# Four heads of the adapter's value product at once in fp32, and every second fp16 copy of the probabilities on ScalarE

## The chip, the cores and the metric

One core of a Trainium2 chip runs the whole program. The metric is the device time in microseconds; the kernel before has a median of 1369.17 us in three runs (1368.82 to 1372.97). The engines are named as the profile names them: PE (TensorE, with PEld for its weight loads), DVE (VectorE), ACT (ScalarE), POOL (GpSimd) and SP (SyncE, whose queue issues DMAs).

## What is computed

The program is a stack of eight blocks on x, 4 sequences of 256 tokens with 256 features. The change lies in the fifth (number 4 counted from 0), an attention with 32 heads of 8 features and an adapter of 256 tokens (`ctx_2048`), whose values are scaled by tanh of a gate for each head:

```python
def _L2_xattn_ref(hidden_states, attention_mask, adapter, Wq, Wk, Wv, Wo, gate):
    ...
    q = q * cos + _rotate_half(q) * sin
    k = k * cos + _rotate_half(k) * sin
    scores = jnp.einsum('bhqd,bhkd->bhqk', q, k) * inv_sqrt_d
    scores = scores + attention_mask
    scores = jnp.maximum(scores, jnp.finfo(scores.dtype).min)
    w = jax.nn.softmax(scores.astype(jnp.float32), axis=-1).astype(q.dtype)
    attn_output = jnp.einsum('bhqk,bhkd->bhqd', w, v)
    ...
    a_scores = jnp.einsum('bhqd,bhkd->bhqk', q, a_k) * inv_sqrt_d
    a_scores = jnp.tanh(gate) * jax.nn.softmax(a_scores.astype(jnp.float32), axis=-1).astype(q.dtype)
    attn_output = attn_output + jnp.einsum('bhqk,bhkd->bhqd', a_scores, a_v)
    attn_output = attn_output.transpose(0, 2, 1, 3).reshape(bsz, q_len, hid)
    return attn_output @ Wo
```

## The kernel before

Each engine has its own instruction stream, written out in program order, and semaphores tie the streams together. Nothing reorders the work but the code itself; the lags below (`VALUE_LAG`, `ADAPTER_LAG` and so on) say how many units later a step stands on its engine.

The attention (`attention4` on each engine) goes over 8 groups of 4 heads, and in a group over 16 units, 128 in all. A **unit** is one tile of 128 queries and one pair of heads. An **adapter step** k, 128 too, is one head of one sequence with all its 256 queries; four steps (`m`, 32 of them) are the four heads of a sequence.

For unit n:

- PE (`scores`, L1557) makes the scores against the own keys and against the adapter's keys, 32 rows by 256 columns each; the latter are only there for the maximum.
- DVE (`maxima`, L2646 and twice L2652) takes the two maxima of the adapter's scores, adds the mask and takes the maxima of the own ones. `chain` counts units that are done.
- ACT makes the negated maximum (L1939) of the next unit and the exponentials (L1951, two of 128x256, fp32) into one of three buffers `p4`.
- The probabilities are split into two fp16 parts in one of four buffers `p4_hl` (`c_hi`, `c_lo`): the high part is a copy, which POOL makes (`low_part`, L985), in every fourth unit ACT (`act_casts`, L1960); the low part is POOL's subtraction (L987). Either copy waits until the transpose out of that buffer, four units earlier, has landed (`land4`).
- SP transposes both parts with one DMA into one of six buffers `p4_t` (L668), five units ahead of their use.
- PE (`values`, L1082, 12 matmuls with 9 moving columns) multiplies the transposed probabilities by the values, high and low, with a column of ones that gives the sum.

For adapter step k, seven units later:

- PE (`adapter_score`, L1607, two matmuls) makes the scores with keys on the partitions, 128x512, in PSUM bank 4 or 5, so that no transpose is needed. They stand among the matmuls of the unit's scores: the one after the third, the other after the fourth.
- ACT (`adapter_exponential`): where k % 4 is 3 (`whole`), one exponential to fp32 (L1926); otherwise one to fp16 (L1932) and one to fp32 in place in PSUM (L1933).
- DVE (`adapter_low`, L2683, `LOW_LAG` 9) subtracts the two in the three split steps.
- PE (`adapter_values`, `ADAPTER_VALUE_LAG` 10): in the split steps 12 fp16 matmuls (L1082), otherwise 4 fp32 matmuls (L1627), all with the probabilities as weights, 128x128, and 9 moving columns.

POOL also stages queries and keys for the next groups (L935 to L955: queries at units 2 and 3 of a group, the rotated keys at 8 and 9, the adapter's keys at 12 and 13) and puts the maxima into the staged queries once in four units (L999 to L1003). L949, a clearing of 128x64, stands once in a group, in unit 2. SP turns the staged tiles (three of 128x1024 a group in units 1, 3 and 5, L646, and four small ones, L655). `normalise` on DVE (L2671 to L2674) divides by the sums, twice a group. After the last unit POOL goes on to the weights of block 5, which it splits into `w_hi` and `w_lo` (L775 to L779), four blocks ahead of PE.

## Time and profile before

| | |
|---|---|
| median of three runs | 1369.17 us (1368.82 to 1372.97) |
| the profiled execution: span | 1367.2 us |
| PE, DVE, ACT, POOL busy in the span | 1083.8, 1081.2, 760.6, 740.3 us |
| first and last unit's exponentials | 776.2 and 1063.7 us |
| output projection's first transposes on PE | 1080.1 us |

The span is the profiled execution's own time from its first to its last instruction; the median is of other executions, 2.0 us above it. The attention takes some 300 us of it, and the rest of the program isn't touched but for what is said on block 5. Of an operation that is followed at once by another, the time until the next one's start is what it costs its engine; its own duration is longer, since the engines overlap ends and starts.

### The profile page before, as it was taken

To read this page: it belongs to the slowest core of one execution; us is meant where nothing else is said; L and a number is where in the kernel's file an instruction comes from. 1 tells how busy PE (TensorE), PEld (TensorE's weight loads), DVE (VectorE), ACT (ScalarE), POOL (GpSimd) and SP (SyncE) were. 2 spreads that over 40 slices of the span, in tenths; PEclk is the share of its full clock that TensorE was granted. 3 is DMA by queue.
4 is the path that set the end of the run, shared out by engine and by line. 5 is a ranking of instruction groups with operands and counts; after the bars stand their busy time and mean duration, and the time that the engine had idled before them with its cause. 6 is when DMAs were issued, how large, how long until landed. Compare 5 with 4: busy or idle time off the path is not lost.

```text
span 1367.2 us, 30738 instructions
## 1 busy us (share of the span) xinstructions
PE 1083.8 (79%) x11431; PEld 709.4 (52%) x11431; DVE 1081.2 (79%) x2447; ACT 760.6 (56%) x1506; POOL 740.3 (54%) x831
## 2 busy tenths in 40 slices
PE   5830799971699889658998558878888899996998
PEld 3520699951333223537876425555555655653565
DVE  7889577666999999688985798888889576669784
ACT  4437333331698898324443369989999442334432
POOL 5797677755101500023343379889888738671361
PEclk9955899995655555769999855555555599997999
DMA  9952355542499999327962258899899411110000
GB/s 354 404 223 89 101 129 124 130 132 66 73 183 170 175 187 179 87 55 192 227 199 83 56 102 147 156 150 152 147 150 150 89 43 47 59 47 23 24 24 31
DMA packets 401923, 176.33 MB, mean 129 GB/s; under 512 B 364912, under 2 KB 383600, under 8 KB 399344
## 3 DMA queue, kind: packets, MB, share of 16 engines
q1 hardware_dynamic: 395680, 158.80, 51.1%
q0 software_dynamic: 4800, 13.11, 3.3%
q10 hardware_dynamic: 1296, 2.48, 0.6%
q8 instruction: 90, 1.47, 0.5%
q14 instruction: 57, 0.47, 0.1%
HBM read 63.04 MB, written 22.81 MB: 63 GB/s over the span
## 4 chain that ended last, share of the span: by engine, by line
PE 39%; DVE 30%; POOL 9%; ACT 7%; DMA 7%; issue 6%; SPq 2%; ACTq 0%; POOLq 0%; DVEq 0%
PE s_all L1082 24%; DVE small L2572 8%; PE bank L1082 4%; POOL ffbuf L855 2%; PE s_all L1492 2%; POOL c_hi L987 2%; DVE small L2575 2%; DMA xt_hi<-c_lo 2%; PE s_all L1089 2%; PE s_all L1300 1%; POOL c_lo L987 1%; POOL c_hi L985 1%; PE bank L1300 1%; PE bank L1627 1%; ACT arena L1742 1%
## 5 line engine op out<-in xcount | busy, mean ns | idle before, releaser
L1082 PE MATMUL s_all<-xt_hi,arena 128*96 128x128 f16 (+2 forms) x1448 | 201.2, 276 | 11.3 <-DVE xt_lo L2070 5.4
L1889 ACT ACTIVATE arena<-s_all,small 128x1024 int16<-128x1024 f32 x128 | 154.1, 1204 | 19.6 <-DVE small L2575 10.1
L2572 DVE TENSOR_REDUCE small<-s_all 128x1 f32<-128x1024 f32 x128 | 155.5, 1215 | 7.3 <-PE s_all L1492 7.3
L1492 PE MATMUL s_all<-arena 32*128 32x512 f16 x256 | 130.2, 611 | 9.4 <-ACT arena L1889 4.5
L1082 PEld LDWEIGHTS s_all<-xt_hi,arena 128*128 128x128 f16 (+1 forms) x1448 | 104.5, 106 | 61.7 <-DVE xt_lo L2070 6.1
L880 POOL DMA_INDIRECT arena<-rows,slot_misc x24 | 26.2, 1093 | 184.3 <-DVE slot_misc L2216 172.0
L1089 PE MATMUL s_all<-zeros 128*128 128x512 f16 x124 | 40.1, 490 | 105.4 <-DVE moments L2055 57.1
L775 POOL TENSOR_TENSOR arena<-arena,ws_col 128x768 f16<-128x768 f32 (+1 forms) x36 | 50.4, 1399 | 134.7 <-PE bank L1082 120.1
L1082 PEld LDWEIGHTS bank<-arena 128*128 128x128 f16 x2088 | 100.3, 105 | 38.6 <-issue 14.7
L1082 PE MATMUL bank<-arena 128*128 128x9 f16 (+1 forms) x2088 | 114.5, 191 | 7.2 <-DVE arena L2420 3.3
L1557 PE MATMUL s_all<-arena 32*128 32x256 f16 x512 | 91.6, 399 | 35.7 <-DVE small L2652 32.5
L1951 ACT ACTIVATE arena<-ffbuf,small 128x256 f32<-128x256 f32 x256 | 115.7, 507 | 0.2
L1082 PE MATMUL s_all<-arena 128*96 128x96 f16 (+4 forms) x1260 | 103.7, 248 | 7.4 <-DMA arena<-xt_hi 3.7
L1082 PEld LDWEIGHTS s_all<-arena 128*96 128x96 f16 (+4 forms) x1260 | 84.7, 115 | 29.2 <-issue 10.7
L2420 DVE TENSOR_TENSOR arena<-ffbuf,arena 128x512 f16<-128x512 f32 x72 | 74.9, 1041 | 29.8 <-ACT arena L1781 29.6
L2652 DVE CUSTOM_DVE_ANT_0 ffbuf<-s_all,ffbuf 128x256 f32<-128x256 f32 x256 | 97.0, 416 | 0.0
L1607 PE MATMUL s_all<-arena 32*128 32x256 f16 x256 | 77.3, 403 | 23.6 <-DVE arena L2683 19.0
L2683 DVE TENSOR_TENSOR arena<-s_all,arena 128x512 f16<-128x512 f32 x96 | 66.2, 689 | 35.5 <-ACT s_all L1933 35.5
L1774 ACT ACTIVATE ffbuf<-s_all 128x512 f32<-128x512 f32 x72 | 42.7, 592 | 89.2 <-PE s_all L1082 89.2
L1082 PE MATMUL s_all<-xt_lo,arena 128*128 128x512 f16 (+2 forms) x472 | 89.7, 306 | 1.1 <-issue 0.8
L2414 DVE SCALAR_TENSOR_TENSOR ffbuf<-s_all,ffbuf 128x512 f32<-128x512 f32 x72 | 49.5, 688 | 51.8 <-ACT ffbuf L1774 51.6
L1781 ACT ACTIVATE arena<-ffbuf 128x512 f16<-128x512 f32 x72 | 45.3, 629 | 81.1 <-DVE ffbuf L2414 81.1
(403 smaller groups left out, 2821.2 us busy)
## 6 DMA issues: line engine op xcount, KB each, us to landing
arena<-in_w_pairs SPq DMA_DIRECT2D x16, 1024.0 KB, 9.9
arena<-in_w_experts SPq DMA_DIRECT2D x48, 320.0 KB, 4.5
arena<-in_w_blocks SPq DMA_DIRECT2D x36, 384.0 KB, 3.0
slots<-zeros SPq DMA_DIRECT2D x1, 8064.0 KB, 31.6
outs<-xn SPq DMA_DIRECT2D x63, 128.0 KB, 2.0
arena<-in_w_attn SPq DMA_DIRECT2D x4, 512.0 KB, 10.1
arena<-arena SPq DMA_TRANSPOSE x122, 2.8
x<-in_x_in SPq DMA_DIRECT2D x2, 512.0 KB, 4.5
```

Of the source, the lines that this page charges most:

```text
L775: nc.gpsimd.tensor_tensor(hi, w, ws_col[:, 0:1].broadcast_to([P, used]), ALU.mult).then_inc(s_g, 1)
L1082: m = nc.tensor.matmul(outp, lhs, rhs, start=(first and n == 0), stop=(last and n == len(steps) - 1), skip_group_check=True)
L1089: nc.tensor.matmul(bank[3][:, :], zeros16[:, 0:P], zeros16[:, :], start=True, stop=True, skip_group_check=True)
L1492: m = nc.tensor.matmul(bank[2 * (n % S2_BUFS) + h][:, :], turned[s][0][r:r + 32, i * P:(i + 1) * P], turned[s][1][r:r + 32, h * HALF:(h + ...
L1557: return nc.tensor.matmul(bank[2 * (n % 2) + h][:, a_ * S:(a_ + 1) * S], q_t[r:r + 32, i * P:(i + 1) * P], (k_t, ak_t)[a_][r:r + 32, b * S ...
L1607: return nc.tensor.matmul(bank[4 + k % 2][:, kt * S:(kt + 1) * S], turned[s][2][r:r + 32, j * P:(j + 1) * P], q2_t[m % 2][r:r + 32, :], st ...
L1889: nc.scalar.activation(p2[n % P2_BUFS], s2[n % S2_BUFS], ACT.Exp, bias=small[:, 1, s * L2_UNITS + v:s * L2_UNITS + v + 1], scale=scale_g[s ...
L1951: m = nc.scalar.activation(p4[n % P4_BUFS][:, h, :], masked[:, n % 2, h, :], ACT.Exp, bias=small[:, 1, c:c + 1], scale=1.0)
L2420: nc.vector.tensor_tensor(hid_lo[:, h, :], hid[:, h, :], hid_hi[:, h, :], ALU.subtract).then_inc(s_hl, 1)
L2572: nc.vector.tensor_reduce(small[:, 0, c:c + 1], s2[(g * L2_UNITS + v) % S2_BUFS], AX.X, ALU.max).then_inc(G[2, "chain"], 1)
L2652: m = nc.vector.tensor_tensor_reduce(out=masked[:, n % 2, h, :], in0=bank[2 * (n % 2) + h][:, 0:S], in1=mask_sb[:, b, q, :], scale=1.0, sc ...
L2683: nc.vector.tensor_tensor(hl[:, HALF:2 * HALF], bank[4 + k % 2][:, :], hl[:, 0:HALF], ALU.subtract).then_inc(a4_alo, 1)
```

## The change

1. **The adapter's values** are kept whole in fp32 for all heads (`av_w`), in two places. POOL's preparation is two multiplications by the gate in place of one, a copy, a cast and a subtraction.
2. **The adapter's probabilities** are fp32 in all steps, one exponential each, in 8 buffers (`pa_t`, `PA_BUFS` 2 to 8). Five of these lie in `cwt`, `hid_hi`, `hid_lo` and `w_hi`, two new tiles `ot4` in `w_lo`. `adapter_low` is gone.
3. **The value product** is made for four heads in one go (`adapter_values(m)`, 11 units behind): values as weights (128 rows, 9 columns), probabilities moving (256 columns, fp32), 8 matmuls, and the head's output on the partitions from 32 x head. It goes to bank 4 or 5, whichever is free, so the scores' banks now alternate over five uses, not four (`score_bank`, `turned_bank`).
4. **DVE** copies these 128x256 out of PSUM (`evict_adapter`, in unit 4m + 13, behind the unit's maxima).
5. **PE** turns them back with two fp32 matmuls against columns of the identity, 36 wide (`turn_adapter`, 14 units behind). `normalise` waits for these.
6. **Waits of the adapter's score** of step k: where k % 4 is 1, for the exponential of step k - 1; where it is 2, for the eviction; otherwise for the exponential of k - 2. Before, it was step k - 2 in all cases.
7. **POOL** starts block 5 only when the last of the 32 products is turned.
8. **ACT** makes the fp16 copy of the probabilities in every second unit (`n % 2 == 1`).

```diff
-PA_BUFS = 2
-AHL_BUFS = 4
+PA_BUFS = 8
...
-LOW_LAG = 9
-ADAPTER_VALUE_LAG = 10
+ADAPTER_VALUE_LAG = 11
+EVICT_LAG = 13
+SELECT_LAG = 14
...
+        def score_bank(k):
+
+            return bank[4 + (k + max(k - 1, 0) // HPG) % 2]
+
+        def turned_bank(m):
+
+            return bank[4 + ((HPG + 1) * (m + 1)) % 2]
...
         def act_casts(n):
 
-            return n % 4 == 3
...
+            return n % 2 == 1
...
                     if act_casts(n):
-                        pool.wait_ge(a4_hia, n // 4 + 1)
+                        pool.wait_ge(a4_hia, n // 2 + 1)
                     else:
                         nc.gpsimd.tensor_copy(hl[:, 0:HALF], p).then_inc(a4_hi, 1)
-                        pool.wait_ge(a4_hi, n + 1 - n // 4)
+                        pool.wait_ge(a4_hi, n // 2 + 1)
...
                 if l == 5:
                     pool.wait_ge(ex_y, TILES1 + QUADS * CHUNKS)
+                    pool.wait_ge(a4_apv, L4_ALL // HPG)
...
-                    if kt == 0 and k > 1 and whole(k - 2):
-                        pe.wait_ge(a4_aexp, n_whole(k - 2) + 1)
+                    if kt == 0 and k > 2 and k % HPG == 2:
+                        pe.wait_ge(a4_oe, k // HPG)
+                    elif kt == 0 and k > 2 and k % HPG == 1:
+                        pe.wait_ge(a4_aexp, k)
                     elif kt == 0 and k > 1:
-                        pe.wait_ge(a4_alo, n_split(k - 2) + 1)
+                        pe.wait_ge(a4_aexp, k - 1)
...
+                    pe.wait_ge(a4_aexp, m * HPG + HPG)
+                    for kt in range(2):
+                        for head in range(HPG):
+                            k = m * HPG + ADAPTER_HEADS.index(head)
+                            mm = nc.tensor.matmul(turned_bank(m)[32 * head:32 * head + VC, 0:S],
+                                                  adapter_v(2 * b + kt, g * HPG + head),
+                                                  pa_t[k % PA_BUFS][:, kt * S:(kt + 1) * S], start=(kt == 0),
+                                                  stop=(kt == 1), skip_group_check=True)
+                    mm.then_inc(a4_ot, 1)
+
+                def turn_adapter(m):
+
+                    b = m % B
+                    pe.wait_ge(a4_oe, m + 1)
+                    for qt in range(2):
                         i = 2 * b + qt
...
+                        mm = nc.tensor.matmul(bank[6 + b // 2][:, c:c + HPG * VC], ot4[m % 2][:, qt * P:(qt + 1) * P], pick_heads,
+                                              start=True, stop=True, skip_group_check=True)
+                    mm.then_inc(a4_apv, 1)
...
+                    if k >= PA_BUFS:
+                        act.wait_ge(a4_ot, (k - PA_BUFS) // HPG + 1)
+                    nc.scalar.activation(pa_t[k % PA_BUFS], score_bank(k)[:, :], ACT.Exp, scale=1.0 / KS
+                                         ).then_inc(a4_aexp, 1)
...
+                def evict_adapter(m):
+
+                    dve.wait_ge(a4_ot, m + 1)
+                    if m > 1:
+                        dve.wait_ge(a4_apv, m - 1)
+                    nc.vector.tensor_copy(ot4[m % 2], turned_bank(m)[:, 0:S]).then_inc(a4_oe, 1)
```

PE, in the steady part of the attention, some two units of before. L1557 and L1607 are the unit's and the adapter's scores; L1082 with 9 columns are value products, 12 to a unit and 12 to a split adapter step (24 where both read the same), and L1627 is the fp32 product, in two halves with the next unit's own products between them.

```order
L1627 MATMUL bank<-arena 128x9 x2
L1557 MATMUL s_all<-arena 128x256 x3
L1607 MATMUL s_all<-arena 128x256
L1557 MATMUL s_all<-arena 128x256
L1607 MATMUL s_all<-arena 128x256
L1082 MATMUL bank<-arena,xt_lo 128x9 x12
L1627 MATMUL bank<-arena 128x9 x2
L1082 MATMUL bank<-arena 128x9 x12
L1557 MATMUL s_all<-arena 128x256 x3
L1607 MATMUL s_all<-arena 128x256
L1557 MATMUL s_all<-arena 128x256
```

The same engine after. L1549 and L1601 are the scores, L1074 the unit's value products, L1613 the new product of four heads and L1626 the turning back of an earlier one.

```order
L1074 MATMUL bank<-arena,xt_lo 128x9 x12
L1626 MATMUL bank<-ident,arena 128x36 x2
L1549 MATMUL s_all<-arena 128x256 x3
L1601 MATMUL s_all<-arena 128x256
L1549 MATMUL s_all<-arena 128x256
L1601 MATMUL s_all<-arena 128x256
L1074 MATMUL bank<-arena 128x9 x12
L1613 MATMUL s_all<-arena 9x256 x8
L1549 MATMUL s_all<-arena 128x256 x3
```

The adapter's products of four units stand in one block behind one unit's own products, and the next unit's scores behind the block; the other three units have none.

ACT before, two units: L1951 the exponentials, L1939 the next negated maximum, L1960 the fp16 copy, L1926, L1932 and L1933 the adapter's exponentials.

```order
L1951 ACTIVATE arena<-ffbuf,small 128x256 x2
L1939 ACTIVATE small<-small,ln_ps 128x2
L1926 ACTIVATE arena<-s_all 128x512
L1951 ACTIVATE arena<-ffbuf,small 128x256 x2
L1939 ACTIVATE small<-small,ln_ps 128x2
L1960 ACTIVATE c_lo<-arena 128x512
L1932 ACTIVATE arena<-s_all 128x512
L1933 ACTIVATE s_all<-s_all 128x512
L1951 ACTIVATE arena<-ffbuf,small 128x256 x2
```

ACT after, three units: L1932 is now the unit's exponentials, L1920 the negated maximum, L1941 the copy, and L1914 the adapter's only exponential.

```order
L1932 ACTIVATE arena<-ffbuf,small 128x256 x2
L1920 ACTIVATE small<-small,ln_ps 128x2
L1941 ACTIVATE c_lo<-arena 128x512
L1914 ACTIVATE arena<-s_all 128x512
L1932 ACTIVATE arena<-ffbuf,small 128x256 x2
L1920 ACTIVATE small<-small,ln_ps 128x2
L1914 ACTIVATE arena<-s_all 128x512
L1932 ACTIVATE arena<-ffbuf,small 128x256 x2
L1920 ACTIVATE small<-small,ln_ps 128x2
L1941 ACTIVATE c_hi<-arena 128x512
```

The copy stands ahead of the adapter's exponential in every second unit, and no step has a second exponential.

POOL before, from one unit whose copy ACT makes (its subtraction alone) to the next: L985 copies, L987 subtracts, L935 and L939 stage keys.

```order
L987 TENSOR_TENSOR c_lo<-arena,c_lo 128x512
L985 CAST c_hi<-arena 128x512
L987 TENSOR_TENSOR c_hi<-arena,c_hi 128x512
L935 CAST arena<-arena 128x32x8 x2
L985 CAST c_hi<-arena 128x512
L987 TENSOR_TENSOR c_hi<-arena,c_hi 128x512
L939 TENSOR_TENSOR arena<-arena 128x32x8
L985 CAST c_lo<-arena 128x512
L987 TENSOR_TENSOR c_lo<-arena,c_lo 128x512
```

POOL after, the same units: L977 copies, L979 subtracts, L937 and L941 stage.

```order
L979 TENSOR_TENSOR c_lo<-arena,c_lo 128x512
L977 CAST c_hi<-arena 128x512
L979 TENSOR_TENSOR c_hi<-arena,c_hi 128x512
L937 CAST arena<-arena 128x32x8 x2
L979 TENSOR_TENSOR c_hi<-arena,c_hi 128x512
L941 TENSOR_TENSOR arena<-arena 128x32x8
L977 CAST c_lo<-arena 128x512
L979 TENSOR_TENSOR c_lo<-arena,c_lo 128x512
```

One of the three copies has gone, and its subtraction now stands behind ACT's copy.

## Rows read from the trace of the kernel before

**Rows 1.** The table of stretches: busy time and count of each engine, clock, DMA
```profile
core 0: us, PE busy (x) PEld busy (x) DVE busy (x) ACT busy (x) POOL busy (x), PEclk, DMA share, GB/s
840.00:1040.00 200.00, 168.25 (x2620) 114.27 (x2620) 174.32 (x555) 180.08 (x452) 177.14 (x276) 0.50 0.91 150
```
**Rows 2.** Order of time on POOL (start, duration): the first and the sixth of six clearings
```profile
830.07 0.15 POOL L949 MEMSET arena<- 128x64 f16 x1
...
1007.11 0.15 POOL L949 MEMSET arena<- 128x64 f16 x1
```
**Rows 3.** ACT, 840 to 1040: the copy's group (busy, mean ns, idle before); order of time
```profile
L1960 ACT ACTIVATE c_lo<-arena 128x512 f16<-128x512 f32 x22 | 13.8, 629 | 19.9 <-DMA xt_hi<-c_lo 7.9 <-DMA arena<-c_lo 7.7 <-DMA xt_lo<-c_lo 4.1
L1951 ACT ACTIVATE arena<-ffbuf,small 128x256 f32<-128x256 f32 x181 | 81.5, 504 | 0.0
...
962.16 0.29 ACT L1939 ACTIVATE small<-small,ln_ps 128x2 f32<-128x2 f32 x1
962.35 0.62 ACT L1960 ACTIVATE c_lo<-arena 128x512 f16<-128x512 f32 x1
962.87 0.58 ACT L1932 ACTIVATE arena<-s_all 128x512 f16<-128x512 f32 x1
963.34 0.59 ACT L1933 ACTIVATE s_all<-s_all 128x512 f32<-128x512 f32 x1
963.86 0.90 ACT L1951 ACTIVATE arena<-ffbuf,small 128x256 f32<-128x256 f32 x2
...
970.05 0.30 ACT L1939 ACTIVATE small<-small,ln_ps 128x2 f32<-128x2 f32 x1
```
**Rows 4.** POOL, 840 to 1040: the groups of the copy; order of time of one copy
```profile
L985 POOL CAST c_hi<-arena 128x512 f16<-128x512 f32 x46 | 28.0, 610 | 10.6 <-DMA xt_lo<-c_hi 4.0 <-DMA arena<-c_hi 3.0 <-ACT arena L1951 2.4
L985 POOL CAST c_lo<-arena 128x512 f16<-128x512 f32 x23 | 14.1, 611 | 3.0 <-DMA xt_lo<-c_lo 2.0 <-DMA xt_hi<-c_lo 0.5
...
926.57 0.61 POOL L985 CAST c_lo<-arena 128x512 f16<-128x512 f32 x1
927.26 1.17 POOL L987 TENSOR_TENSOR c_lo<-arena,c_lo 128x512 f16<-128x512 f32 x1
```
**Rows 5.** Waits of SP's DMA queue, 840 to 1040 (us in total, times, longest)
```profile
SPq L668 <- POOL c_lo L987: 29.7, 28, 1.8
SPq L668 <- POOL c_hi L987: 26.9, 35, 1.4
```
**Rows 6.** DVE, 840 to 1040: groups of the subtraction and of a narrow operation
```profile
L2683 DVE TENSOR_TENSOR arena<-s_all,arena 128x512 f16<-128x512 f32 x68 | 46.9, 689 | 23.2 <-ACT s_all L1933 23.2
...
L2674 DVE TENSOR_TENSOR xn<-arena 128x128 f32<-128x128 f32 x11 | 4.6, 420 | 0.4
```
**Rows 7.** Order of time on PE: a unit with a split step, the fp32 product
```profile
1047.24 0.40 PE L1557 MATMUL s_all<-arena 32*128 32x256 f16 x2
...
1048.13 0.46 PE L1082 MATMUL bank<-arena 128*128 128x9 f16 x12
1048.52 0.40 PE L1557 MATMUL s_all<-arena 32*128 32x256 f16 x2
...
1051.75 1.00 PE L1627 MATMUL bank<-arena 128*128 128x9 f32 x4
1052.68 0.39 PE L1557 MATMUL s_all<-arena 32*128 32x256 f16 x2
```
**Rows 8.** Order of time on PE, block 3, by weights' rows*columns: full-width and narrow matmuls
```profile
666.63 1.04 PE L1300 MATMUL bank<-ffbuf,arena 128*128 128x256 f16 x8
...
681.45 0.61 PE L1082 MATMUL s_all<-arena 96*96 96x256 f16 x7
...
681.65 0.52 PE L1082 MATMUL s_all<-arena 96*32 96x256 f16 x9
```
**Rows 9.** Order of time on PE: the output projection's fp32 transposes
```profile
1080.13 3.68 PE L1431 MATMUL s_all<-ident,xn 128*128 128x128 f32 x16 [1.30 <-DVE xn L2674]
```
**Rows 10.** Order of time: POOL's first and last operation on block 5's weights, PE's first use
```profile
1066.44 1.47 POOL L775 TENSOR_TENSOR arena<-arena,ws_col 128x768 f16<-128x768 f32 x1
...
1085.89 1.64 POOL L779 TENSOR_TENSOR arena<-arena 128x768 f16<-128x768 f32 x1
...
1100.41 0.60 PE L1082 MATMUL s_all<-xt_hi,arena 128*128 128x512 f16 x2 [1.74 <-DVE xt_lo L2070]
```

123 lines of the change are left out of this document (34 added, 89 removed).

## The prediction

> **What bounds the kernel now.** I read the stage table first, for the stretch in which the third attention runs at its steady pace [rows 1]: PE, DVE, ACT and POOL are all busy for 84 to 90% of it, DMA for 91%, and PE has the lower clock, 0.50 (1.2 GHz). Four engines so close together say that the mean decides nothing, and that the waits must be read. Second, the pace: POOL clears one staging tile once in 16 units, and these clearings give 177.04 us for five groups, 35.4 us each [rows 2]. Third, the ACT engine's groups and its order of time [rows 3]. Its largest entries have no idle time before them; the only idle time is 19.9 us ahead of its fp16 copy (L1960), which waits for a DMA. Busy 180.1 plus 19.9 is the 200 us of the stretch: ACT never waits for anything else. From the ACTIVATE that begins at 962.16 to the same one four units later at 970.05 are 7.89 us without any wait, 31.6 us a group; 35.4/200 of the 19.9 us are 3.5 more, and this makes 35.1 of the 35.4. So **ACT sets the pace**, with the landing of one transpose in four on top. Fourth, POOL: 13.6 us of idle time in 200 ahead of its copies [rows 4], 2.4 us a group, so its own work would take 33.0 a group. It is the next one. The DMA queue of SP waits for POOL for 56.6 of 200 us [rows 5]; its own work is 143.4, 25.4 us a group.
>
> **ScalarE's exponentials.** Three units in four have two exponentials of the adapter's scores, one to fp16 and one to fp32. The second goes: L1933 starts at 963.34 and the next operation at 963.86 [rows 3], 0.52 us, 12 times a group: -6.2. The copy is made in 8 units, not 4; one takes 962.35 to 962.87, 0.52: +2.1. ACT comes to 31.6 - 4.1 = 27.5 us a group.
>
> **POOL's copies.** Four of them go each group. A copy begins at 926.57 and the subtraction behind it at 927.26 [rows 4], 0.69: -2.8, so 33.0 - 2.8 = 30.2 us a group. That is now more than ACT has, so POOL is late next.
>
> **VectorE.** 12 subtractions go and 4 evictions of 128x256 come. The subtraction is 689 ns in its row, and 23.2 us of idle time before it go with it [rows 6]. The eviction has no row; bounds are 420 ns (L2674, half as many columns) and 689 (twice as many), and I take 0.45, since the wide operation's extra time is for another 256 columns. In sum -8.3 + 1.8 = -6.5 us a group, all of it beside POOL's work. DVE was busy 174.3 of 200 us, 30.9 a group, and comes to 24.4. Each eviction stands between two units' maxima, which wait behind it if the product is late.
>
> **TensorE.** A unit's scores and value products begin at 1047.24 and end where the adapter's product begins, at 1048.13: 0.89 us. The split product (12 matmuls) takes until 1048.52, 0.39; the fp32 one 1051.75 to 1052.68, 0.93 [rows 7]. Four units: 4 x 0.89 + 3 x 0.39 + 0.93 = 5.7 us of the 8.85 that four units take, so PE has slack. In place of the last two terms (2.1) come eight fp32 matmuls of 9 weights columns and 256 moving ones, and two with 36 moving columns. Nothing of this shape is in the trace, so I bound it. Passes: 16 fp32 transposes with 128 moving columns at the low clock take 3.68 us [rows 9], that is (3.68 - 0.42)/15 = 0.217 each, two cycles a column; for 256 columns 0.43. A real fp32 product may have to take both halves of both operands, twice that, 0.87; I take this one, as the careful end. Concurrency: the products of the four heads go to output partitions 0, 32, 64 and 96. The third layer's stack does the like: nine 96x32 matmuls of 256 columns, on three strips, all within 0.52 us, while eight full-width ones one after the other need 1.04 [rows 8]. So strips run side by side, three at least, and I take four: two rounds of 0.87, 1.7 us. Ends: 0.87 (two cycles, four at once) and 7.0 (four cycles, one at a time). With the two wide-weight matmuls (0.43, by the same 0.217) and the changes of array mode, PE has 4 x 0.89 + 1.7 + 0.4 + 0.2 = 5.9 us in four units where it had 5.7. Nothing is gained or lost on PE, and the block of 1.7 us in every fourth unit hides in the 2 us a unit: the next unit's scores are issued at most a microsecond late, and DVE, with 24.4/16 = 1.5 us of work on a unit, has half a microsecond to spare in each.
>
> The change of mode has a row: full strips to narrow ones, the last 96x96 matmul starts at 681.45 and the first narrow one at 681.65, 0.20 us against the usual 0.11 [rows 8]. That is 0.09 us each, twice more per block, under 6 us in all 32 blocks, beside POOL's work. The Trainium skill (TensorEngine Tiling (Array Packing), Tiling Modes) says that switching the tiling mode, unlike changing the tile, drains TensorE; it speaks against the change, and the row agrees. If these drains stood on the path, the gain below would be 19 us and not 25.
>
> **New waits.** The adapter's score of a group's second head now waits for the exponential just before it (two before, until now), which stands behind ACT's copy and so behind a landing; the third head's waits for the eviction. Behind both, on PE, stands the last of the next unit's score matmuls, and DVE waits for that. ACT runs ahead of POOL by up to three units, and I give these waits nothing, but keep them for the range. ACT's copy now meets the DMA in every second unit; while POOL sets the pace this stall is inside ACT's 35 - 27.5 us of slack.
>
> **Layer 5's weights.** POOL may not start them before the last adapter product, because their place holds probabilities now. It started at 1066.44 and split four blocks until 1087.5, 5.3 us each; PE first needs one at 1100.41, and its last value products end before 1080 [rows 7, 9, 10]. So the first block would be ready some 15 us early: cost nothing. Without this cover it would be 5.3 us. POOL's shorter preparation of the adapter's values lies ahead of an idle stretch: nothing.
>
> **Sum.** A group after lies between POOL's 30.2 without any wait and 32.6 with its 2.4 us of waits as they are. I take 32.0, near the upper end, since the DMA queue has the same 23 issues in less time and the two new waits exist: 35.4 - 32.0 = 3.4 us. Six groups of this kind make 20.4; the last, without staging, 3; the first, half of it bound by DVE's rotations, 1; the tail, 1. Together 25.4 us off the profiled execution's 1367.2, 1341.8. The median of the runs is 1369.2, 2.0 above that span, so **1343.8**.
>
> **Rivals.**
> (a) The strips don't run side by side for fp32 operands: one at a time, with four cycles a column, eight take 7.0 us; four units are 3.6 + 7.0 + 0.6 = 11.2 us on PE, 44.8 a group, 9.4 more than now. Over seven groups +66, about 1435, **slower**. The point from which PE decides is a block of about 3.8 us (POOL's 8.0 for four units less 4.2). The fp16 strips of [rows 8] speak against it; that no row has fp32 strips leaves it open. Chance 0.07.
> (b) Two at a time: a block of 3.5, 7.7 us in four units, level with POOL. With in-order waits for landings I reckon 34 a group: -10 to -12, about 1358. Chance 0.09.
> (c) The DMA queue, or the new waits, take POOL's place: 23 issues of 1.1 us (25.4/23) are 25.4, but 12 of them fall in the first seven units, and ACT, DVE and POOL wait for the landings there. A group stays at 33.5: -13 to -16, about 1354. For it: DMA busy 0.91. Against it: POOL and ACT both get more slack toward a late landing. Chance 0.14.
> (d) All waits are absorbed: POOL's 30.2 and nothing else, with a shorter tail: -36 to -40, about 1332. Chance 0.08.
> (e) ACT was not what set the pace, or the gain is lost as a whole: 1369. The absence of any other idle time on ACT speaks against it. Chance 0.04.
> The forecast, 31.0 to 32.8 a group and 1339 to 1350, has 0.58.
>
> **How the numbers follow.** 1344 is the likeliest case. The range 1332 to 1359 takes in (b), (c) and most of (d). A measurement here can tell 0.3%, 4 us, from no change. Faster by more: 0.58 + 0.09 + 0.14 + 0.08 = 0.89; the same, 0.04; slower, 0.07.
>
> **What would show it.** Right: 31 to 33 us between POOL's clearings; ACT with idle time that others end (POOL or DMA), busy under 85%; eight 9-column matmuls within some 1.9 us; PE's clock still 0.50; layer 5 starting as soon after the output projection as before. Wrong: 9-column matmuls that start 0.4 us or more apart one by one (a, b); more idle time of PE ahead of the adapter's scores, ended by ACT, with DVE idle behind it (c); a group of 35 with POOL idle for longer than now (e).

## The result, and the profile after

| | median of the runs | lowest to highest | profiled span |
|---|---|---|---|
| before | 1370.26 us (6 runs) | 1366.65 to 1376.53 | 1367.2 us |
| after | 1360.64 us (6 runs) | 1352.22 to 1361.99 | 1354.6 us |

The ratio is 0.9913, 95% interval [0.9891, 0.9935]: faster by 0.9%, some 12 us, where 25.4 were forecast. The median lies 1.6 us above the range. The profiled execution is one of the shorter ones (1356.44 us), so that the spans differ by 12.6 us and the medians by 9.6.

First the table of stretches of the kernel after, in the stretch of [rows 1], with the same columns.

```profile
840.00:1040.00 200.00, 175.43 (x2183) 85.08 (x2183) 151.15 (x533) 167.16 (x426) 172.20 (x264) 0.50 0.94 156
```

The shares of DVE and ACT fell as foreseen and POOL's hardly. PE's rose from 168 to 175 us, but a group is shorter now: PE is busy for 29.7 us of a group before and 29.8 after. DMA's share rose from 0.91 to 0.94. Next the order of time on POOL, the clearings that answer to [rows 2] (start, duration).

```profile
786.51 0.15 POOL L951 MEMSET arena<- 128x64 f16 x1
825.09 0.15 POOL L951 MEMSET arena<- 128x64 f16 x1
...
995.81 0.15 POOL L951 MEMSET arena<- 128x64 f16 x1
```

From the clearing at 825.09 to the last are 170.72 us, five groups of **34.1 us**; before it was 35.4, and 32.0 was forecast. The whole difference can be laid out along such rows. Here are the first clearing of the kernel before and the last exponentials of a self-attention's unit in either (first before, then after), and PE's first use of block 5's weights after.

```profile
787.71 0.15 POOL L949 MEMSET arena<- 128x64 f16 x1
...
1063.29 0.95 ACT L1951 ACTIVATE arena<-ffbuf,small 128x256 f32<-128x256 f32 x2
```

```profile
1049.88 0.90 ACT L1932 ACTIVATE arena<-ffbuf,small 128x256 f32<-128x256 f32 x2
...
1067.46 2.82 PE L1423 MATMUL s_all<-ident,xn 128*128 128x128 f32 x12 [2.08 <-DVE xn L2655]
...
1088.82 0.60 PE L1074 MATMUL s_all<-xt_hi,arena 128*128 128x512 f16 x2 [1.74 <-DVE xt_lo L2051]
```

Set beside [rows 2], [rows 9] and [rows 10]: 1.2 us are gained ahead of the clearings in the first group, 3.8 in the first group, 6.3 in the next five (1.3 each, 3.4 forecast), 2.1 up to the last exponential. The tail from there to the output projection is 17.6 us where it was 16.8, so 0.7 are lost, another 1.1 are lost ahead of block 5, and 1.0 is gained behind it. The sum is the 12.6 us between the spans.

The stretch that the change is about, called the attention from here on, runs from the clearing in the first group to the output projection's first transposes. It takes 292.4 us before (787.71 to 1080.13) and **281.0** after (786.51 to 1067.46). It is a better measure for small edits than the whole time. What lies ahead of it hardly differs between the kernels below, in e1 and the kernel after not at all, and yet it ended between 781.7 and 795.1 us in their traces.

POOL's groups after (busy, mean ns, idle before), which answer to [rows 4]:

```profile
L979 POOL TENSOR_TENSOR c_lo<-arena,c_lo 128x512 f16<-128x512 f32 x48 | 55.6, 1158 | 11.4 <-ACT c_lo L1941 7.8 <-DMA xt_hi<-c_hi 1.3
L979 POOL TENSOR_TENSOR c_hi<-arena,c_hi 128x512 f16<-128x512 f32 x48 | 55.3, 1157 | 7.2 <-ACT c_hi L1941 4.7 <-DMA arena<-c_lo 0.4
L977 POOL CAST c_lo<-arena 128x512 f16<-128x512 f32 x24 | 14.7, 615 | 2.5 <-DMA xt_hi<-c_lo 2.1 <-DMA arena<-c_lo 0.2
L977 POOL CAST c_hi<-arena 128x512 f16<-128x512 f32 x24 | 14.7, 611 | 4.7 <-DMA xt_hi<-c_hi 1.5 <-ACT arena L1932 1.4 <-DMA xt_lo<-c_hi 0.8
```

Before, the same groups had 10.6 and 3.0 us of idle time ahead of the copies [rows 4], and these ahead of the subtractions, which the prediction left out:

```profile
L987 POOL TENSOR_TENSOR c_hi<-arena,c_hi 128x512 f16<-128x512 f32 x46 | 53.2, 1156 | 3.7
L987 POOL TENSOR_TENSOR c_lo<-arena,c_lo 128x512 f16<-128x512 f32 x45 | 52.0, 1156 | 3.9 <-ACT c_lo L1960 1.3 <-DMA xt_lo<-c_hi 0.6
```

Over exactly five groups, from clearing to clearing, with the columns of [rows 1] (before, then after):

```profile
830.07:1007.11 177.04, 148.44 (x2319) 100.62 (x2320) 154.00 (x491) 159.01 (x400) 158.83 (x251) 0.50 0.91 150
```

```profile
825.09:995.81 170.72, 149.17 (x1846) 72.17 (x1843) 127.58 (x447) 141.78 (x363) 148.24 (x232) 0.50 0.93 157
```

This is the balance of the miss. Before, POOL was busy for 31.8 us of a group and idle for 3.6; after, it is busy for 29.6 and idle for 4.5. The change took 2.1 us of work from POOL, and 0.9 us of waiting came in its place; 1.3 a group are left. Of POOL's 25.8 us of idle time in the 200 of the rows above, 12.5 end with ACT's copy (before, 1.3 ahead of the subtractions), and that copy itself waits for a landing; ACT's groups, as in [rows 3]:

```profile
L1941 ACT ACTIVATE c_lo<-arena 128x512 f16<-128x512 f32 x24 | 15.1, 630 | 25.4 <-DMA arena<-c_lo 11.6 <-DMA xt_hi<-c_lo 6.9 <-DMA xt_lo<-c_lo 6.8
L1941 ACT ACTIVATE c_hi<-arena 128x512 f16<-128x512 f32 x23 | 14.3, 621 | 5.9 <-DMA xt_hi<-c_hi 2.4 <-DMA xt_lo<-c_hi 2.2 <-DMA arena<-c_hi 1.2
```

The view that should have been read first is the chain of waits (each step followed back to what released it), restricted to the steady stretch of 840 to 1030 us. Its heads, of the kernel before and of the kernel after:

```profile
by line: POOL c_hi L987 11.9%; DMA xt_hi<-c_lo 11.3%; issue 10.7%; POOL c_lo L987 9.6%; POOL c_hi L985 8.8%; DMA xt_lo<-c_lo 5.1%; DMA arena<-c_hi 5.1%; DMA arena<-c_lo 4.3%; ACT arena L1951 3.9%; POOL c_lo L985 3.6%; ACT s_all L1933 3.2%; 
```

```profile
by line: issue 12.6%; POOL c_hi L979 12.6%; POOL c_lo L979 10.0%; DMA arena<-c_lo 7.8%; DMA xt_lo<-c_lo 7.4%; DMA xt_hi<-c_hi 7.3%; ACT arena L1932 5.2%; DMA xt_hi<-c_lo 5.2%; POOL c_hi L977 4.7%; ACT arena L1914 3.9%; POOL c_lo L977 3.5%; 
```

Before, the entries shown give POOL 34%, the landings of transposes 26% and ACT 7%. After it is POOL 31%, landings 28%, ACT 9%. A piece of it in order of time, after (start, us, what):

```profile
932.19 0.05 POOL c_hi L979
932.24 3.31 DMA xt_hi<-c_lo
...
935.63 0.64 ACT c_lo L1941
...
936.33 4.94 DMA xt_lo<-c_hi
...
941.36 0.64 ACT c_hi L1941
...
942.15 0.75 POOL c_hi L979
942.91 3.23 DMA arena<-c_lo
```

A landing frees a copy buffer, the copy is made, the subtraction follows, and its end lets the queue issue the next transpose. In this chain neither ACT nor POOL is the bound by itself.

Last, TensorE's new work, and the waits on DVE and PE between 840 and 1040 us (in total, times, longest):

```profile
925.98 1.90 PE L1613 MATMUL s_all<-arena 128*9 128x256 f32 x16
...
931.71 1.05 PE L1626 MATMUL bank<-ident,arena 128*128 128x36 f32 x4
```

```profile
DVE ffbuf L2633 <- ACT arena L1932: 17.6, 24, 2.8
DVE small L2627 <- PE s_all L1549: 16.1, 23, 2.4
DVE arena L2664 <- PE s_all L1613: 14.0, 17, 1.1
PEld s_all L1601 <- ACT arena L1914: 13.3, 15, 2.4
...
PE s_all L1601 <- DMA arena<-arena: 12.5, 13, 2.4
```

PE waits for the turned queries of a batch ("arena<-arena" ahead of the adapter's score) and for ACT's exponential, and DVE's first maxima (L2627) for PE.

### The profile page after: what moved, and what is told of

It reads as the page before. It is cut to its first block, busy times and chain, and to the rows that moved or that the text cites. A ratio compares the mean times of both kernels' runs of the same rounds, so it can differ in the third digit from the quotient of the medians.

```text
span 1354.6 us, 29101 instructions
## 1 busy us (share of the span) xinstructions
PE 1081.1 (80%) x10663; PEld 665.2 (49%) x10663; DVE 1036.5 (77%) x2383; ACT 731.1 (54%) x1442; POOL 721.2 (53%) x796
## 4 chain that ended last, share of the span: by engine, by line
PE 36%; DVE 29%; POOL 11%; DMA 8%; issue 7%; ACT 7%; SPq 2%; ACTq 0%; POOLq 0%; DVEq 0%
PE s_all L1074 23%; DVE small L2553 8%; PE bank L1074 3%; POOL ffbuf L857 2%; POOL c_hi L979 2%; POOL c_lo L979 2%; PE s_all L1484 2%; PE s_all L1292 2%; DVE small L2556 1%; DVE arena L2220 1%; PE bank L1292 1%; DMA arena<-c_lo 1%; ACT arena L1732 1%; DVE ffbuf L2395 1%; DVE stats L2030 1%
## 5 line engine op out<-in xcount | busy, mean ns | idle before, releaser
L1074 PE MATMUL s_all<-xt_hi,arena 128*96 128x128 f16 (+2 forms) x1448 | 201.1, 276 | 12.5 <-DVE ffbuf L2395 5.6
L1074 PEld LDWEIGHTS s_all<-xt_hi,arena 128*128 128x128 f16 (+1 forms) x1448 | 104.2, 106 | 63.3 <-DVE xt_lo L2051 5.9
L1932 ACT ACTIVATE arena<-ffbuf,small 128x256 f32<-128x256 f32 x256 | 115.0, 500 | 0.2
L1549 PE MATMUL s_all<-arena 32*128 32x256 f16 x512 | 90.2, 398 | 28.7 <-DVE small L2633 25.0
L1074 PE MATMUL s_all<-arena 128*96 128x96 f16 (+4 forms) x1260 | 104.0, 248 | 7.2 <-DVE arena L2401 3.3
L2627 DVE TENSOR_REDUCE small<-s_all 128x2 f32<-128x512 f32 x128 | 87.8, 686 | 19.6 <-PE s_all L1549 18.7
L1074 PEld LDWEIGHTS s_all<-arena 128*96 128x96 f16 (+4 forms) x1260 | 85.2, 116 | 28.6 <-issue 10.9
L1601 PE MATMUL s_all<-arena 32*128 32x256 f16 x256 | 76.9, 403 | 21.2 <-DMA arena<-arena 14.3
L1074 PE MATMUL s_all<-xt_lo,arena 128*128 128x512 f16 (+2 forms) x472 | 89.7, 306 | 0.1
L979 POOL TENSOR_TENSOR c_lo<-arena,c_lo 128x512 f16<-128x512 f32 x64 | 74.2, 1159 | 15.5 <-ACT c_lo L1941 11.2
L979 POOL TENSOR_TENSOR c_hi<-arena,c_hi 128x512 f16<-128x512 f32 x64 | 74.1, 1162 | 14.5 <-ACT c_hi L1941 11.3
```

The source lines that it names most:

```text
L979: nc.gpsimd.tensor_tensor(hl[:, HALF:2 * HALF], p, hl[:, 0:HALF], ALU.subtract).then_inc(a4_lo, 1)
L1074: m = nc.tensor.matmul(outp, lhs, rhs, start=(first and n == 0), stop=(last and n == len(steps) - 1), skip_group_check=True)
L1549: return nc.tensor.matmul(bank[2 * (n % 2) + h][:, a_ * S:(a_ + 1) * S], q_t[r:r + 32, i * P:(i + 1) * P], (k_t, ak_t)[a_][r:r + 32, b * S ...
L1601: return nc.tensor.matmul(score_bank(k)[:, kt * S:(kt + 1) * S], turned[s][2][r:r + 32, j * P:(j + 1) * P], q2_t[m % 2][r:r + 32, :], star ...
L1932: m = nc.scalar.activation(p4[n % P4_BUFS][:, h, :], masked[:, n % 2, h, :], ACT.Exp, bias=small[:, 1, c:c + 1], scale=1.0)
L2627: nc.vector.tensor_reduce(small[:, 0, c + 32:c + 34], s2_all[:, 2 * (n % 2):2 * (n % 2) + 2, S:2 * S], AX.X, ALU.max)
```

## The experiments

All eighteen runs, with the length of a group (mean of five, between POOL's clearings) and of the attention. The ratio is to the kernel before in the same set, over all executions; the last two columns are read from one trace of each kernel.

| run | edit | ratio, 95% interval | group, us | attention, us |
|---|---|---|---|---|
| (before) | | | 35.4 | 292.4 |
| (after) | | 0.9913 [0.9891, 0.9935] | 34.1 | 281.0 |
| e1 | product alone | 0.9929 [0.9901, 0.9957] | 34.6 | 286.3 |
| e2 | copies alone | 0.9996 [0.9978, 1.0015] | 35.7 | 297.6 |
| e3 | ACT's exponential first | 0.9906 [0.9877, 0.9935] | 33.8 | 279.6 |
| e4 | PE's score last | 0.9898 [0.9865, 0.9932] | 34.0 | 280.2 |
| e6 | transposes halved | 0.9850 [0.9815, 0.9886] | 33.0 | 273.0 |
| e7 | six copy buffers | 0.9881 [0.9852, 0.9910] | 33.8 | 280.2 |
| e8 | halved, on the kernel before | 0.9936 [0.9911, 0.9962] | 34.1 | 284.6 |
| e9 | lags one later | 0.9951 [0.9928, 0.9975] | 34.7 | 289.0 |
| e10 | e9 and six buffers | 0.9917 [0.9892, 0.9942] | 34.0 | 284.4 |
| e11 | e3, e4, e7, e9 | 0.9924 [0.9900, 0.9948] | 33.9 | 285.9 |
| e12 | e11, halved | 0.9906 [0.9869, 0.9943] | 33.2 | 280.5 |
| e13 | e9 with strips apart | 0.9893 [0.9849, 0.9936] | 33.8 | 281.0 |
| e14 | e11 with strips apart | 0.9895 [0.9857, 0.9933] | 34.1 | 281.1 |
| e15 | e14, halved | 0.9828 [0.9801, 0.9854] | 33.2 | 274.7 |
| e16 | product cut in two | 0.9999 [0.9979, 1.0018] | 35.0 | 293.9 |
| e17 | half of the product | 0.9852 [0.9814, 0.9890] | 33.6 | 276.7 |
| e20 | e3, e4, e7 | 0.9862 [0.9838, 0.9885] | 33.8 | 279.1 |
| e21 | e15, half product, later normalising | 0.9818 [0.9782, 0.9854] | 32.1 | 268.4 |

**Each part of the change alone (e1, e2).**

```
# e1, on the kernel after
-            return n % 2 == 1
+            return n % 4 == 3
# e2, on the kernel before
-            return n % 4 == 3
+            return n % 2 == 1
```

> The changed kernel with the copy on ScalarE in every fourth unit, as before: the new value product alone. By the single operations POOL has 33.0 us a group again and ACT 31.6 - 6.2 = 25.4. Theory L (the landings of the transposes, which gate each copy into a buffer four units later, now set the pace): POOL's own 33.0 plus 1 to 2 us of waits, a group of 34 to 35 us, 1358 to 1364 us, within 0.3% of the changed kernel. Theory W (the new waits of the adapter's score on PE set it): the exponential stands behind fewer copies, so the pace is better than the changed kernel's 34.2, 1350 to 1356. If the parts simply add up as in the prediction (ACT's time was all): as good as both parts, 1348 to 1356.

> The kernel before with the fp16 copy on ScalarE in every second unit: that part alone. If ACT set the pace before, this is slower: ACT has 31.6 + 2.1 = 33.7 us a group, and the landings it waits for are met twice as often, 3.5 to 7 us, so 37 to 40 us a group and 1382 to 1400 us. If POOL and the landings had set it (theory L for the kernel before too), the copies help or do nothing: 1362 to 1372.

By the ratios the product alone gives 0.9929, nearly all of the gain, and the copies alone nothing. The traces say it more exactly. In e1 the attention is 6.1 us shorter than before, about half of the 11.4 us of both parts together, and what precedes it was 4.8 us shorter in e1's profiled execution than in that of the kernel after. e2's profiled execution is the longest of its ten (1380.18 us, median 1370.25), and its attention is 5.2 us longer than before. Here are the five groups of e1 and of e2 (columns as in [rows 1]), and ACT's copy in e1 between 840 and 1030 us.

```profile
823.58:996.59 173.01, 148.46 (x1843) 72.20 (x1840) 128.21 (x451) 130.82 (x341) 158.90 (x252) 0.50 0.94 154
```

```profile
836.92:1015.60 178.68, 153.67 (x2324) 102.45 (x2320) 156.35 (x491) 169.40 (x422) 147.88 (x232) 0.50 0.92 149
```

```profile
L1941 ACT ACTIVATE c_lo<-arena 128x512 f16<-128x512 f32 x23 | 14.5, 630 | 45.4 <-DMA arena<-c_lo 17.9 <-DMA xt_lo<-c_lo 15.0 <-DMA xt_hi<-c_lo 12.5
```

| a group, us | length | ACT busy | POOL busy | POOL idle |
|---|---|---|---|---|
| before | 35.4 | 31.8 | 31.8 | 3.6 |
| product alone (e1) | 34.6 | 26.2 | 31.8 | 2.8 |
| copies alone (e2) | 35.7 | 33.9 | 29.6 | 6.2 |
| both (after) | 34.1 | 28.4 | 29.6 | 4.5 |

The product took 5.6 us of work a group from ACT, and the group became 0.8 us shorter; in ACT's row 45.4 us of waiting for landings came up in 190. The copies added 2.1 us to ACT's work in e2, which would have made groups of 37 to 40 us if ACT had set the pace; they are 35.7. **ACT did not set the pace.** The copies took 2.1 us a group from POOL, and most of it came back as POOL's idle time: 1.7 us between e1 and the kernel after, 2.5 between the kernel before and e2. So the copies shorten a group by 0.5 us where the product stands (the first group, which has more staging, by 3.3), and by nothing where it does not; the prediction had 2.8 for them.

**The two new waits (e3, e4).**

```
# e3: ACT, adapter_exponential(n - ADAPTER_LAG) ahead of the fp16 copy of unit n
# e4: PE, in scores(n, k)
-                    if 0 <= k < L4_ALL:
-                        adapter_score(k, 0)
                     if n < L4_ALL:
                         score(1, 1).then_inc(G[4, "s"], 1)
+                    if 0 <= k < L4_ALL:
+                        adapter_score(k, 0)
```

> The changed kernel with ACT's two steps in the other order: the adapter's exponential ahead of the fp16 copy, so that a late landing no longer holds the exponential, nor the adapter's score on PE that waits for it. Theory W: the 13 us that PE's weight loads wait for that exponential in 190 us go, and most of DVE's 16 us of idle time ahead of the scores' maximum; a group of 32 to 33 us, 1344 to 1352. Theory L: the landing gates the copy all the same, POOL waits for it, and nothing but 0.5 us of the copy's place changes: 1357 to 1364.

> The changed kernel with both matmuls of the adapter's score behind the unit's last score matmul on PE, so that DVE's work on the next unit no longer stands behind the waits of the adapter's score (exponential, eviction, turned queries). Theory W: DVE's 15.7 us of idle time ahead of its reduction go, 1344 to 1354. Theory L: DVE has slack and its idle time only moves: 1357 to 1364.

Medians 1356.55 and 1355.74 us. The edits did what they say: with the exponential first no wait of PE for ACT is left ahead of L1601, and with the score last DVE's wait for PE ahead of its first maxima falls from 15.7 to 1.1 us in 190. But in e4 DVE then waits 21.9 us for ACT's exponentials (17.4 in the kernel after). A group loses 0.4 and 0.2 us, the attention 1.4 and 0.8. The medians lie 4 to 5 us below that of the kernel after, but both intervals overlap its interval, and the traces do not show such a gain. Theory W falls as the main cause; theory L's waits are left as they were (24.3 us on the one copy in e4).

**Landings: bytes or delay (e6, e7, e8).**

```
# e6, e8: half of the columns
-   sp.dma_start(p4_t[...].rearrange("p (k q) -> p k q", k=NT), p4_hl[n % HL_BUFS], transpose=True)
+   sp.dma_start(p4_t[...][:, 0:HALF].rearrange("p (k q) -> p k q", k=NT // 2),
+                p4_hl[n % HL_BUFS][:, 0:HALF], transpose=True)
# e7
-HL_BUFS = 4
+HL_BUFS = 6
```

> The kernel after, but each unit's transposing DMA turns the high half of the fp16 probabilities alone (1024 columns become 512), and TensorE's low products read the turned high half in its place. Left out: the low half's part of the self-attention's values, so the output differs. All of ScalarE's, GpSimd's and VectorE's work stays. Theory D (the transposing DMAs set layer 4's pace: their engines are busy for 94% of the stretch 840 to 1030 us, and the copies wait for their landings): the groups of 16 units fall from 34 us to what is late next, GpSimd's own 30 to 31 us, so six groups give 18 to 24 us, the first and the last give some more, and the time is 1330 to 1342 us. Theory W (semaphore turns among TensorE, ScalarE and VectorE set the pace, and the landings only fill idle time): the groups stay within 0.5 us of 34, and the time is 1355 to 1361 us.

> The kernel after, with six buffers for the fp16 copies (high and low) that the transposing DMAs read, where there were four: a copy then waits for the landing of the transpose of six units before, not of four. The bytes and the number of DMAs stay. If it is the delay of each landing (3.3 us from issue) that holds the copies (theory L), two units more of slack take the waits of GpSimd and ScalarE on landings away, the groups fall to 30.5 to 32 us, and the time is 1335 to 1347 us. If it is the throughput of the 16 DMA engines that is used up (theory D), the queue only gets longer, the groups stay at 33.5 to 34.3 us, and the time is 1352 to 1361 us. Theory W: no change either, 1355 to 1361.

> The kernel before, with the same halved transposes as the first run of this set (the high half of the probabilities alone is turned, the low products read it too; left out is the low half's part of the self-attention's values, so the output differs). It tells what bound the kernel before. If the landings did (35.4 us a group, with ScalarE's own work at 31.6 and GpSimd's at 33.0), the groups fall to 33 to 33.5 us, and the time is 1352 to 1358 us. If ScalarE's and GpSimd's own work and the turns between them did, whatever the landings, the groups stay at 35 to 35.5 us and the time at 1366 to 1372 us.

Halving leaves the low half out of the result and leaves each engine its work. It shortens a group by 1.1 us in the kernel after and by 1.3 in the kernel before, and the attention by 8.0 and 7.8: landings were on the chain in both. But neither D nor W gets its number, and e8 lies between its two cases. The stretch of e6, and the issues of one buffer's transposes with the median time to landing, first in the kernel after, then in e6:

```profile
840.00:1030.00 190.00, 166.83 (x2167) 83.33 (x2160) 149.72 (x527) 166.04 (x421) 168.78 (x260) 0.50 0.57 97
```

```profile
arena<-c_lo SPq DMA_TRANSPOSE x15, 3.3
```

```profile
arena<-c_lo SPq DMA_TRANSPOSE x16, 2.5
```

The DMA engines went from 0.94 to 0.57 busy, and the median landing only from 3.3 to 2.5 us. If each half of the bytes takes 0.8, then 1.7 us of a landing do not depend on the bytes. The Trainium skill (DMA: Bandwidth & Descriptors, Anatomy of one DMA — SWDGE (gpsimd) path) puts the fixed part of a DMA at about 2.0 us, mostly the receipt of the last write, for DMAs that GpSimd issues; these, issued by SyncE, are close to it. With the DMA engines little more than half busy a group still takes 33.0 us, so their throughput is worth 1.1 us at most. Whether it was the lighter load on the engines or the shorter landing that gave them was not told apart.

With six buffers (e7) no copy of ACT's waits for a landing any more. Theory L wanted groups of 30.5 to 32 us from that, and missed: it gives 0.3 us a group, since another wait comes in its place, ahead of ACT's adapter exponential:

```profile
L1918 ACT ACTIVATE arena<-s_all 128x512 f32<-128x512 f32 x92 | 53.9, 585 | 26.1 <-PE s_all L1605 25.8
```

**Turned queries (e9 to e13).** PE waits for the queries' landing in every fourth unit; in the chain of waits of e7 that landing is the largest entry, 14.1%. Starting the adapter's chain one unit later gives them time.

```
-ADAPTER_LAG = 7
-ADAPTER_VALUE_LAG = 11
-EVICT_LAG = 13
-SELECT_LAG = 14
+ADAPTER_LAG = 8
+ADAPTER_VALUE_LAG = 12
+EVICT_LAG = 14
+SELECT_LAG = 15
# e13 and e14 besides
-ADAPTER_HEADS = (0, 2, 1, 3)
+ADAPTER_HEADS = (2, 0, 3, 1)
```

> The kernel after, with every step of the adapter's chain (score, product, eviction, turn back) one unit later against the self-attention's units. Theory Q: the turned queries of a batch, which GpSimd's maxima and a transposing DMA make, land late for the adapter's score; TensorE waits for them some 12 us in 190 us of the steady stretch (over 1 us in every fourth unit), with the next units' scores queued behind. One unit more takes that wait away (idle of TensorE ahead of the adapter's score, ended by a DMA, falls from 12 to under 4 us); if it is on the path, the groups fall by 2 to 4 us, and the time is 1335 to 1349 us. Theory R (a ring of several short waits, each of which takes the place of another): TensorE's wait on the DMA goes, the groups fall by under 1 us, and the time is 1353 to 1361 us.

> The lags of the run before in this set together with the six copy buffers of an earlier run. With six buffers alone ScalarE no longer waited for landings but 26 us in 190 for TensorE's adapter score, so the two waits may only replace each other, and both have to go. Theory Q with R: neither idle shows on ScalarE, GpSimd is busy over 92% of the stretch, the groups are 31 to 32.5 us, and the time is 1338 to 1347 us. If a third thing holds the ring (the product's 1.9 us block ahead of a unit's scores on TensorE, or VectorE's maxima waiting for ScalarE's exponentials), the groups stay at 33 to 34 us and the time at 1351 to 1358 us.

> All four edits at once: the lags one later, six copy buffers, ScalarE's adapter exponential ahead of its fp16 copy, and TensorE's adapter score behind the unit's last self-attention score. Each of these alone gave 0 to 6 us. Theory R: waits of one ring only go when all are eased, and the groups come to GpSimd's own 30.2 to 31.5 us, the time to 1332 to 1343 us. If TensorE's product block holds the ring, the groups stay at 33 us or more, and the time is 1348 to 1356 us.

> The four edits of the run before, and the transposes halved besides (the high half of the probabilities alone is turned and read twice; left out is the low half's part of the self-attention's values, so the output differs). If the DMA engines' throughput is the floor once the ring's waits are eased (94% busy at 34 us a group, so 32 us a group at the full rate), this falls by 1.5 to 3 us a group below the run before, to 30 to 31 us and 1325 to 1338 us. If GpSimd's own work or TensorE is the floor, it gives under 0.5 us a group and stays within 4 us of the run before.

> The adapter's chain one unit later, as in an earlier run, but with its heads' order changed too (2, 0, 3, 1), so that the adapter's score again uses other row strips of TensorE than the self-attention's scores issued with it. In the earlier run both were on the same strips, one behind the other: the adapter's score came 0.2 us later in each unit and TensorE was busy for 183 of 190 us, not 166, which hid what the lag does. Theory Q (the late turned queries are on the path): TensorE is busy for about 166 of 190 again, its wait on the DMA ahead of the adapter's score is under 4 us, groups of 31 to 33 us, and 1338 to 1350 us. Theory R: the wait goes, the groups stay within 0.7 us of 34, 1353 to 1361 us.

e9 to e12 do not test what they were made for, and told something else. One unit of lag turns the parity, so that the adapter's score meets the self-attention's scores on the same 32 rows of the array, and they no longer run side by side. PE was busy for 183 to 189 of 190 us, so the groups of 34.0 and 33.9 us in e10 and e11 tell nothing of the waits that these were to ease. In e12 PE was nearly the whole chain:

```profile
867.07 1.83 PE s_all L1617 x16
868.90 0.54 PE s_all L1553 x4
869.44 0.42 PE s_all L1605 x2
869.86 0.41 PE bank L1078 x12
870.27 0.54 PE s_all L1553 x4
...
873.03 0.91 PE bank L1630 x4
...
875.31 1.81 PE s_all L1617 x13
```

This is the cleanest price list of the new product: 1.83 us for the block, 0.91 for the turn back (0.98 from its first matmul to the next scores), 1.37 for a unit with its scores serial; 8.24 us for four units are 33.0 a group, the 33.2 measured. e13 keeps the strips apart: 1355.9 us, PE busy for 158 of 190, 0.3 us a group. PE waits no longer for the queries, but it waits as long for ACT's exponential, ahead of the product:

```profile
L1613 PE MATMUL s_all<-arena 128*9 128x256 f32 x368 | 43.6, 623 | 13.0 <-ACT arena L1914 12.5
```

So theory Q has its wait, and theory R has the time. But the edit brought a new wait: the turn back is a unit later too, and `normalise` on DVE waits 12.2 us in 190 for it. That the late queries cost nothing is therefore not shown. A kernel with e13's lags, six buffers and the normalisation one unit later, with nothing left out, was not run.

**All together, and a full queue (e14, e15).** Both have e3, e4, e7 and e13 in one kernel; e15 halves the transposes besides.

> The four edits at once (lags one later, six copy buffers, ScalarE's adapter exponential first, TensorE's adapter score last), with the heads' order that keeps the strips apart. If ring and strips were all that held the earlier run of the four edits at 34 us a group (TensorE busy for 186 to 189 of 190 us there), the groups come to 31 to 32 us and the time to 1335 to 1345 us; the DMA engines' 94% at 34 us a group bound it at 32. If the product's block of 1.9 us on TensorE, with VectorE's maxima waiting behind it, holds the ring, the groups stay at 33 us or more and the time at 1348 to 1356 us.

> The four edits with the heads' order that keeps the strips apart (34.0 us a group, 1357.58 us), and the transposing DMAs halved besides (the high half of the probabilities alone is turned and read twice; left out is the low half's part of the self-attention's values, so the output differs). There TensorE waited 30.6 us in 190 for landings ahead of its value products and the DMA engines were busy for 93%. Theory D2 (a full DMA queue is the floor once the ring of copies is eased): TensorE's waits on landings go, the groups fall to 31 to 32.5 us, 1334 to 1346 us. Theory R2 (TensorE's own work with the product's block, GpSimd's own 30.2 and the turns among them hold 33 us by themselves, as in the first halved run): groups of 33 us, 1347 to 1353 us.

e14 gives 1357.58 us and 34.1 a group: nothing. Its waits moved to PE's value products (30.6 us in 190; the first row below is the largest part) and to the normalisation, which waits for the turn back that is a unit later now.

```profile
L1078 PE MATMUL bank<-arena,xt_hi 128*128 128x9 f16 x370 | 14.9, 170 | 13.5 <-DMA xt_hi<-c_hi 13.4
```

```profile
L2656 DVE RECIPROCAL small<-bank 128x32 f32<-128x32 f32 x11 | 3.9, 358 | 19.6 <-PE bank L1630 19.6
```

e15 gives 1349.54 us, 8.0 less than e14, and 0.8 us a group. Those are R2's numbers (1347 to 1353, groups of 33); D2 wanted a fall of 12 us or more. The landing counts, and the rest holds 33 us by itself, with 16.0 us in 190 of DVE's waits for the turn back among it.

**The block of the product (e16, e17).**

```
# e16: PE, kt 0 stays, kt 1 one unit later; EVICT_LAG 14, SELECT_LAG 15
-                    if 0 <= k < L4_ALL and k % HPG == 0:
-                        adapter_values(k // HPG)
+                    if 0 <= k < L4_ALL and k % HPG < 2:
+                        adapter_values(k // HPG, k % HPG)
# e17
-                    for kt in range(2):
+                    for kt in range(1):
```

> The kernel after, with the adapter's fp32 product cut in two: the matmuls over the first 128 keys stay where they are, those over the second 128 follow one unit later, and the eviction and the turn back one unit later too. TensorE's work is the same, but the block between two units' scores is 0.95 us in two units in place of 1.9 in one. Theory B (the block delays the next unit's scores by more than VectorE has to spare, and starves VectorE and what hangs on it for over 1 us in every fourth unit): VectorE's idle time ahead of its first maxima, ended by TensorE, falls from 15.7 us to under 9 in 190, and the groups fall by 1 to 3 us, 1340 to 1351 us. Theory R (that wait only takes the place of another): within 3 us of the kernel after, 1354 to 1362 us.

> The kernel after, with the second half of the adapter's fp32 product left out (the matmuls over the second 128 keys of each batch; the output differs). TensorE's block falls from 1.9 to 0.95 us in every fourth unit, 3.8 us a group less work. Theory B: the groups fall by 2 to 4 us, 1335 to 1347 us. If TensorE has the slack that the prediction gave it, nothing changes: groups within 0.5 us of 34, 1355 to 1361 us.

Half the block away (e17) gives 0.9852, 0.6 us a group and 4.3 us in the attention. Theory B wanted 2 to 4 a group, the prediction's slack none: of the 3.8 us a group of work taken away, a sixth shows. And DVE's wait for PE ahead of its first maxima rose from 15.7 to 27.2 us in 190, while PE waited 22.8 us for ACT's exponentials ahead of L1601. Together with e4, where that wait of DVE went with the whole block in place, this shows that it comes mainly from what the adapter's score waits for, and not from the block. The same work in two halves (e16) takes the whole gain back, 1370.93 us. DVE's wait for PE ahead of its first maxima, which theory B wanted under 9 us in 190, rose to 22.3, and its rows show another wait that is as long:

```profile
L2628 DVE TENSOR_REDUCE small<-s_all 128x2 f32<-128x512 f32 x87 | 59.7, 687 | 22.3 <-PE s_all L1549 22.3
...
L2653 DVE RECIPROCAL small<-bank 128x32 f32<-128x32 f32 x11 | 3.9, 358 | 29.1 <-PE bank L1627 29.1
```

The turn back, one unit later, keeps the normalisation waiting 2.6 us each time, and DVE's next maxima stand behind it. The edit cost as much as the whole change had brought. How much of that is the turn back's place, and whether cutting alone would help, was not tried.

**Two last ones (e20, e21).** e20 is e3, e4 and e7 together, with the reference's output. e21 is e15 with half the product, and the normalisation at units 5 and 13 instead of 4 and 12.

> A version that may beat both kernels, with the reference's output: the kernel after with six copy buffers, ScalarE's adapter exponential ahead of its copy, and TensorE's adapter score behind the unit's last score; no lag is changed. Apart they gave 1354.26, 1356.55 and 1355.74 us, against 1360.64 for the kernel after. The chain of waits of the kernel after alternates between GpSimd's subtractions and the landings of the transposes (28% of 190 us); with six buffers it went by the turned queries, TensorE's product and ScalarE. If the gains add, 1343 to 1349 us; if each only takes the place of another, 1351 to 1357 us, which I hold likelier.

> The kernel of the run before that eased the most (lags one later with strips kept apart, six copy buffers, exponential first, score last, transposes halved: 1349.54 us, 33.3 us a group), with two waits more taken away: the second half of the adapter's fp32 product is left out (TensorE's block 0.95 us, not 1.9), and VectorE's normalisation comes one unit later, so that it no longer waits for the turn back (16 us in 190 there). Left out are the low half's part of the self-attention's values and the second 128 keys of the adapter's product, so the output differs. Theory R (no single bound: a ring of near-equal waits): with all of them eased the groups come near GpSimd's own, 30.5 to 32 us, and the time to 1331 to 1343 us. If GpSimd's own work with its waits for ScalarE's copies is more than the 30.2 us that the prediction gave it, the groups stay at 32.5 us or more, and the time at 1344 to 1350 us.

e20: 1353.40 us, ratio 0.9862 [0.9838, 0.9885]. By the medians it is 19 us shorter than the kernel before and some 7 than the kernel after, whose interval its own just clears. The traces show less of the second: its attention is 1.9 us shorter (e7, e3 and e4 alone: 0.8, 1.4 and 0.8, so the gains do not add), and its profiled execution came to the attention 4.0 us sooner, by work that the edits don't touch. That it beats the kernel before is shown; that it beats the kernel after by more than 2 us is not. e21: 1343.37 us and 32.1 a group, just outside theory R's 1331 to 1343 and 30.5 to 32. POOL's rows there:

```profile
L983 POOL TENSOR_TENSOR c_lo<-arena,c_lo 128x512 f16<-128x512 f32 x32 | 37.0, 1156 | 8.5 <-ACT c_lo L1947 7.2
L983 POOL TENSOR_TENSOR arena<-arena 128x512 f16<-128x512 f32 x32 | 36.9, 1155 | 4.5 <-ACT arena L1947 3.0
L983 POOL TENSOR_TENSOR c_hi<-arena,c_hi 128x512 f16<-128x512 f32 x32 | 36.8, 1156 | 5.7 <-ACT c_hi L1947 4.4
```

Over its five groups (822.41 to 983.14) POOL is busy for 146.61 us, 29.3 a group, and idle for 2.8, for the most part until ACT's copy has come. With half the transposes' bytes, half the block and the other waits eased, POOL still does not set the pace alone.

## Why the prediction was wrong

- **"ACT sets the pace": wrong, and the first step that failed.** It was read from one fact, that ACT never waited for anything but a landing. That shows that ACT was always supplied, not that the others waited for it. e1 takes 5.6 us a group from ACT for a gain of 0.8. The landing was taken as 3.5 us on top of ACT's work; in the chain of waits of the same trace it is 26% against ACT's 7%.
- **The step that made the number: "between POOL's 30.2 without any wait and 32.6 with its 2.4 us of waits as they are".** Both terms were misread and the bound did not hold. The 2.4 us are the idle time ahead of the copies alone; with that ahead of the subtractions and the maxima POOL was idle for 3.6 us of a group, so its own work was 31.8, not 33.0. Taking the copies away left 29.6 (30.2 forecast, close by luck: the start was 1.2 too high and the saving 2.1, not 2.8). The waits did not stay: they are 4.5 us, 2.7 more than the 1.8 that the forecast of 32.0 had for them. Of these, 1.2 had been there and were overlooked, and 0.9 are new; the rest is what the forecast took off them. The runs show where the new ones come from: with the copies moved to ACT, POOL's idle time rose from 2.8 (e1) to 4.5 us, and 12.5 of its 25.8 us in 200 end with ACT's copy.
- **What the landings have in it.** With half the bytes (e6) POOL's idle time falls from 4.5 to 3.5 us and the group by 1.1; before, from 3.6 to 2.4 and by 1.3 (e8). So the part of the landings that goes with their bytes explains about a quarter of the waits after. Of the rest the experiments show that no single wait that was eased holds it, and not which of them together do.
- **The sum.** Five groups gave 6.3 us where 17.0 were forecast, 10.7 of the 12.8 us by which the spans differ less than forecast. The last two groups gave 2.1 where 6.4 were forecast, the first 3.8 where it was 1, the tail lost 0.7 where 1 was to be gained. I did not look further into the first group, but neither part alone brings its gain: it is 42.4 us before, 41.9 in e1, 41.8 in e2 and 38.6 after.
- **"12 exponentials go, ACT comes to 27.5"**: right in kind; busy 141.78 us in five groups are 28.4 a group. DVE: 127.58, 25.5 where 24.4 was said; the eviction took 421 ns (0.45).
- **TensorE's block: right, and well bounded.** Four strips run at once at four cycles a column: 1.83 us for eight matmuls until the next scores, 1.7 forecast. The Trainium skill (FP8 and Floating Point Precision, TensorE Precision Notes) has true fp32 take four passes, and the trace agrees: 256 columns by 4 cycles at 1.2 GHz are 0.85 us, and the block has two such rounds. Rivals (a) and (b) are out.
- **"Nothing is gained or lost on PE": right, with two terms wrong that nearly cancel.** The fp32 product before was taken as 0.93 us, from a row of four records [rows 7]. But the trace has two records to each fp32 matmul of this kind (256 for 128 matmuls), so that the row is half of the product, and the whole is some 1.8; PE had 6.5 us of work in four units, not 5.7. The turn back was mis-sized likewise: 0.4 forecast from transposes, 0.91 to 0.98 measured. That half product was the row to take it from: two fp32 matmuls as well, with weights of 128x128, and 0.93 us.
- **"The block hides in DVE's spare time": not refuted.** DVE's wait for PE ahead of its first maxima rose from 1.7 us in 190 before to 15.7 after, but e4 takes it away with the block as it is. Half the block away gave 0.6 us a group, a sixth of the work removed.
- **"New waits: nothing"**: they exist, 13 us in 200 for ACT's exponential, and together with the wait for the turned queries they hold DVE's maxima up (e4). Taken away one at a time they gave 0.4 and 0.2 us a group (e3, e4). The term was small, as said.
- **Copies on ACT, "inside the slack"**: right that ACT had slack (45.4 us in e1). But POOL has to wait for them, and that cost had no term in the sum.
- **Last groups and tail**: PE has the tail's product, turn back and scores one behind the other; what each costs was not taken apart.
- **Layer 5's weights: right.** POOL starts on them at 1065.79 and PE needs one at 1088.82. The clock stayed at 0.50.
- **Rivals.** (c) named a group of 33.5 and about 1354, "the DMA queue or the new waits". It comes closest, and 0.14 was too little for it; but halving the queue's bytes (e6) gave 1.1 us a group, and taking the new waits away 0.2 to 0.4 (e3, e4), so neither took POOL's place alone. (e)'s condition, that ACT was not what set the pace, held, while its time did not.

What stays open: which waits make up the 4.5 us is argued from the chain, not shown by an edit that takes them away. The remaining 32.1 against 29.3 in e21 are waits of POOL for ACT's copies for the most part; what holds ACT there was not taken apart. And single edits worth 0.2 to 0.4 us a group are near what one trace of each can tell.

## What to carry to other kernels

An engine that waits for one thing only is not thereby the one that sets the pace. Follow the chain of waits through the steady stretch, and add up what it passes through: here it was two engines and a landing in a ring of four buffers. When work leaves an engine in such a ring, count all of its idle time and not one group's, and do not take the old waits as an upper bound for the new ones: a step that is handed to another engine has to be waited for. Expect that single waits replace each other. Judge small edits by the stretch that they touch, not by the whole time. Before a step is moved by one unit, look at who shares its rows of the array and who stands behind it.

## What the runs showed of the hardware

- A transposing DMA within SBUF, 128x1024 in fp16: 3.3 us to landing at the median for most buffers, 2.5 with half the columns, up to 5.0 on the chain with others queued; and 156 GB/s at a busy share of 0.94, 97 at 0.57.
- fp32 products with 9 weights columns on four column strips start 7 ns apart and run side by side: two rounds of 256 columns in 1.83 us at 1.2 GHz. The two rounds are 1.71 of it, and 0.12 pass before the next scores start. The block starts 0.10 us behind the last value product, and value products follow each other at 0.03. Both switches of the array's mode together take 0.19 us, and the prediction had kept 0.18.
- fp32 matmuls with weights of 128x128 have two records each, and these start 0.213 us apart at 1.2 GHz, with 9 moving columns (L1627) as with 36 (L1626). So the moving columns did not set their time.
- Fp16 scores on the same 32 rows of the array run one behind the other: 0.96 us for a unit with strips apart, 1.37 with them shared.
